# A first attention that turns its score maxima in halves, and a second one whose projections stand at other steps

### Which function is being tuned?

```python
# layer 0 (in its block): q and k with a rotary half, v from the latent, causal
q = (x @ Wq).reshape(b, t, H, D).transpose(0, 2, 1, 3)
ckv = x @ Wkva
kv_latent, k_rope = (ckv[:, :, :R], ckv[:, :, R:])
...
att = jnp.einsum('bhqd,bhkd->bhqk', q, k) / jnp.sqrt(jnp.float32(D))
att = jnp.where(mask, att, jnp.float32(-jnp.inf))
att = jax.nn.softmax(att, axis=-1)
y = jnp.einsum('bhqk,bhkd->bhqd', att, v)
# layer 1: 16 heads of 8, no mask
query = qt_c + qt_r
key = kt_c + kt_r
attn = jnp.einsum('bhqd,bhkd->bhqk', query, key) / scale
attn = jax.nn.softmax(attn, axis=-1)
out = jnp.einsum('bhqk,bhkd->bhqd', attn, value)
```

### What does the change do?

First attention: maxima are settled, turned, copied and placed per half of the queries (`h = 2n + c`), a group's first half before step 9 of the group before and its second half before its own step 2 (3 in group 0). Score steps of the first half wait for the first row, those of the second half for the second. The units of a group are spread over its steps 1 to 12; the first group's scores begin after 20 units instead of 43, and the other 23 units of its lead are emitted in its first three steps. The keys' and queries' low parts of the lead move in order; the sums are fetched ahead of the placing of the second half, and inverted a quarter into the group instead of half.

Second attention: the projections stand at steps 1, 3, 9 and 11 (they stood at 2, 5, 8 and 11), the keys ("ka") ahead of the shared product ("ct"); the first output item at step 2 instead of 5; the swap of rows by DMA and GpSimd's first mixing (`mix_turn`) are issued earlier.

```diff
-    NQ, NOB, NB, PR, LEAD, NFIRST = 3, 6, 3, 4, 8, 6
+    NQ, NOB, NB, PR, NFIRST = 3, 6, 3, 4, 6
...
+    NORM_AT = FIRST
+
+
+    def turn_steps(n):
+
+        return {3 if n == 0 else 2: 2 * n + 1, NI - 3: 2 * n + 2} if n + 1 < NGR else {2: 2 * n + 1}
...
-    def max_units(n):
-        return [("max", n, qt, p, lo, min(CH, (qt + 1) * 128 - lo)) for qt in range(KT) for p in range(2)
-                for lo in range(0, (qt + 1) * 128, CH)]
+    def max_units(n, halves=range(2)):
+        return [("max", n, qt, p, lo, min(CH, (qt + 1) * 128 - lo)) for c in halves for qt in range(c * KT // 2, (c + 1) * KT // 2)
+                for p in range(2) for lo in range(0, (qt + 1) * 128, CH)]
...
-            out.insert(min(len(out), LEAD + 1 + 2 * k), unit)
+            out.insert(min(len(out), 1 + 2 * k), unit)
...
-    units = max_units(0)
+    units = [("q", 0, p, 0) for p in range(2)] + max_units(0, (0,))
+    units.insert(0, ("k", 0, 0))
+    for k, unit in enumerate([("k", 0, 1), ("q", 0, 0, 1), ("q", 0, 1, 1), ("v", 0)]):
+        units.insert(5 + 2 * k, unit)
+    FIRST_HALF = len(units)
+    TURN_FROM, SCORES_FROM = FIRST_HALF + 2, FIRST_HALF + 5
+    first_parts = {2: (0, 1, 2), 9: (3,), 11: (4,), 13: (5,)}
+    units += max_units(0, (1,))
     for k, unit in enumerate(query_units(1)):
-        units.insert(4 + 4 * k, unit)
-    units = key_units(0) + query_units(0) + units
+        units.insert(SCORES_FROM + 1 + 4 * k, unit)
...
+    emitted_by = {}
+    edges = [(0, 0, 2, SCORES_FROM, phase_from[0])]
+    edges += [(n, 3 if n == 0 else 1, NI if n + 1 < NGR else NI - 1, phase_from[n], phase_from[n + 1]) for n in range(NGR)]
+    for n, first, last, lo, hi in edges:
+        span = [n * NI + k for k in range(first, last + 1)]
+        weight = [STEPS[k % NI][3] + 256 for k in span]
+        total, at, share = sum(cost(u) for u in units[lo:hi]), lo, 0
+        for k, w in zip(span, weight):
+            share += w / sum(weight)
+            while at < hi and sum(cost(u) for u in units[lo:at]) < share * total - 1:
+                at += 1
+            emitted_by[k] = at
+
...
+    order = [("turn", 0)]
+    for n in range(NGR):
+        for i in range(NI):
+            if i in turn_steps(n):
+                order.append(("turn", turn_steps(n)[i]))
+            order += [("s", n, i, p) for p in range(2)]
+    slot = {x: k for k, x in enumerate(order)}
...
-        Q = [sb(f"Q{i}", [128, 2, T]) for i in range(NQ)]
+        Q = [sb(f"Q{i}", [128, 2, 2, CH]) for i in range(NQ)]
...
-            def place_maxima(n):
-                sp.wait_ge(consumed, turn_item(n) + 1)
+            def place_maxima(h):
+                n, c = h // 2, h % 2
+                sp.wait_ge(consumed, slot["turn", h] + 1)
...
                 if n:
+                    fetch_sums(n - 1)
+                place_maxima(2 * n + 1)
+                if n:
                     spread_sums(n - 1)
                 if n + 1 < NGR:
-                    place_maxima(n + 1)
+                    place_maxima(2 * n + 2)
...
-                if i == 0 and p == 0:
-                    pe.wait_ge(summed, turn_of["q", n, 1, 1] + 1)
-                    pe.wait_ge(m_landed[n % 2], 32 * (n // 2 + 1))
+                if kt == 0 and p == 0:
+                    pe.wait_ge(summed, turn_of["q", n, 1, c] + 1)
+                    pe.wait_ge(m_landed[c], 32 * (n + 1))
...
                 for i in range(NI):
-                    if i == TURN_AT and n + 1 < NGR:
-                        turn(n + 1)
+                    if i in turn_steps(n):
+                        turn(turn_steps(n)[i])
...
-            def settle(n):
-                dve.wait_ge(tile_freed, reduced_by[n])
-                if n:
-                    dve.wait_ge(m_turned, n)
-                dve.tensor_tensor(m_neg[:, :, :, :], m_half[:, 0, :, :, :], m_half[:, 1, :, :, :], ALU.min).then_inc(m_ready, 1)
+            def settle(h):
+                tiles = slice(h % 2 * KT // 2, (h % 2 + 1) * KT // 2)
+                dve.wait_ge(tile_freed, reduced_by[h])
+                if h >= 2:
+                    dve.wait_ge(m_turned, h - 1)
+                dve.tensor_tensor(m_neg[h % 2][:, :, :, :], m_half[:, 0, :, :, tiles], m_half[:, 1, :, :, tiles], ALU.min).then_inc(m_ready, 1)
...
-                    if u == (phase_from[n] + phase_from[n + 1]) // 2:
+                    if u == (3 * phase_from[n] + phase_from[n + 1]) // 4:
                         invert(n - 1)
                 if u == len(units) - 2:
                     invert(NGR - 1)
                 take(u)
-                if 2 <= turn_of.get(units[u], 0) < NFIRST:
-                    part_first(turn_of[units[u]] - 2)
-                if units[u][0] == "max" and tile_of[u] + 2 == reduced_by[units[u][1]]:
-                    settle(units[u][1])
+                for r in first_parts.get(u, ()):
+                    part_first(r)
+                if units[u][0] == "max" and tile_of[u] + 2 in ends:
+                    settle(ends[tile_of[u] + 2])
...
@@ -997,13 +1011,13 @@
     HALF = NPAIR // 2
     LEAD, TURNS, INVERT_AT = 8, (6, 14), 8
     NB, PR, NBUF, NOB, NLOAD, MIX = 3, 4, 4, 7, 12, 16
-    PROJECT = [(x, c) for x in ("ct", "ka", "x", "y") for c in range(2)]
+    PROJECT = [(x, c) for x in ("ka", "ct", "x", "y") for c in range(2)]
     AT = {}
     for b in range(1, B):
         for k, (x, c) in enumerate(PROJECT):
-            AT[(b - 1) * NG + k // 4, 2 + 3 * (k % 4)] = (x, b, c)
+            AT[(b - 1) * NG + k // 4, (1, 3, 9, 11)[k % 4]] = (x, b, c)
     for b in range(B - 1):
-        AT[(b + 1) * NG + 2, 5] = ("out", b, 0)
+        AT[(b + 1) * NG + 2, 2] = ("out", b, 0)
         AT[(b + 1) * NG + 3, 2] = ("out", b, 1)
...
                 place_maxima(n, 1)
+                if n % NG < 2 and n // NG + 1 < B:
+                    sp.wait_ge(consumed, item[("ka", "x")[n % NG], n // NG + 1, 1] + 1)
+                    swap_rows(sp, S, 1 - n % NG)
                 if n:
                     spread_sums(n - 1)
                 if n % NG == 1 and n // NG + 1 < B:
-                    sp.wait_ge(consumed, item["x", n // NG + 1, 1] + 1)
-                    swap_rows(sp, S, 0)
                     keep_parts(sp, S, n // NG + 1, 1, mixed, n // NG * MIX + MIX // 2)
                 if n % NG == 2 and n // NG + 1 < B:
                     keep_parts(sp, S, n // NG + 1, 0, mixed, n // NG * MIX + MIX)
@@ -1108,9 +1123,6 @@
                     load(n + 2)
                 if n + 1 < NGR:
                     place_maxima(n + 1, 0)
-                if n % NG == 0 and n // NG + 1 < B:
-                    sp.wait_ge(consumed, item["ka", n // NG + 1, 1] + 1)
-                    swap_rows(sp, S, 1)
...
+                if kind == "ka" and b >= 2:
+                    pe.wait_ge(shifted, b - 1)
                 if kind == "ct":
-                    if b >= 2:
-                        pe.wait_ge(shifted, b - 1)
...
             for n in range(NGR):
                 b = n // NG + 1
-                if n % NG == 1 and b < B:
-                    mix_turn(pool, S, b, 1, mixed, (b - 1) * MIX)
...
                 split(2 * n + 1)
                 if n % NG == 3 and n >= 2 * NG - 1:
                     join(n // NG - 1)
+                if n % NG == 0 and b < B:
+                    mix_turn(pool, S, b, 1, mixed, (b - 1) * MIX)
```

More of the change, by code:

```diff
@@ L563, in latent_scores @@
         if unit[0] == "max":
-            reduced_by[unit[1]] = tiles
+            reduced_by[2 * unit[1] + unit[2] // (KT // 2)] = tiles
     v_tile = {unit[1]: t for unit, t in zip(units, tile_of) if unit[0] == "v"}
     out_tile = {unit[1]: t for unit, t in zip(units, tile_of) if unit[0] == "out"}
-    def emitted(n, i):
[L571 to L589, removed]
+    emitted_by = {}
[10 more added lines that the diff above has]
+            emitted_by[k] = at
+    def emitted(n, i):
+        return emitted_by.get(n * NI + i, SCORES_FROM)
+    order = [("turn", 0)]
[5 more added lines that the diff above has]
+    slot = {x: k for k, x in enumerate(order)}
     sums0 = nc.dram_tensor("sums0", [NGR, HG, T], F32).ap()
@@ L615, in latent_scores @@
         masked = [sb(f"masked{i}", [128, CH], BF16) for i in range(NB)]
-        m_half, m_neg = sb("m_half", [128, 2, 2, 2, KT]), sb("m_neg", [128, 2, 2, KT])
-        m_row = [sb(f"m_row{i}", [4 * KT, 128]) for i in range(2)]
+        m_half, m_neg = sb("m_half", [128, 2, 2, 2, KT]), [sb(f"m_neg{c}", [128, 2, 2, KT // 2]) for c in range(2)]
+        m_row = [sb(f"m_row{c}", [2 * KT, 128]) for c in range(2)]
         ps_st = [ctx.enter_context(nc.psum_tensor(f"l_ps_st{i}", [128, 2, CH], F32)) for i in range(2)]
@@ L638, in place, with fetch_sums @@
             p = units[u][2]
-            return Q[x % NQ][:, p, cols], Qh[x % 2][:, p, cols], Ql[x % 2][:, p, cols]
+            return Q[x % NQ][:, units[u][-1], p, :], Qh[x % 2][:, p, cols], Ql[x % 2][:, p, cols]
         @block.sync
         def _(sp):
-            def place_maxima(n):
```

(76 more changed lines are left out.)

1 line of the change is left out of this document (removed).

### What does the profiler show before the change?

One profiled execution on the slowest core, in us unless ns is written; L12 is line 12 of the kernel. 1 busy time (PEld: TensorE's weight loads), 2 busy tenths in 40 slices (PEclk: granted clock), 3 DMA queues, 4 the chain that ended last, 5 costly groups with the idle time before them and its releaser, 6 DMA issues. The chain is left out here.

```text
span 2244.6 us, 32882 instructions
## 1 busy us (share of the span) xinstructions
PE 1875.0 (84%) x12121; PEld 681.8 (30%) x12121; DVE 1455.9 (65%) x3072; ACT 1106.2 (49%) x1366; POOL 652.2 (29%) x794
## 2 busy tenths in 40 slices
PE   5645679999999999999569968888888888887888
PEld 3213223333333333333243321211211121122556
DVE  2865556666566656654134578999889889983353
ACT  2413124444444444445313327777777778875422
POOL 0000533544465545442120401511510611101042
PEclk9858569999999999999869979999999999999789
DMA  2000000000000000000021100111111111100414
GB/s 89 29 0 1 0 1 12 12 12 12 11 12 21 12 12 12 12 12 15 18 84 47 66 1 26 49 62 37 49 45 44 59 40 36 40 12 11 150 32 132
DMA packets 58572, 74.51 MB, mean 33 GB/s; under 512 B 23832, under 2 KB 40088, under 8 KB 58284
## 3 DMA queue, kind: packets, MB, share of 16 engines
q1 hardware_dynamic: 56556, 67.67, 9.5%
q0 software_dynamic: 1280, 2.62, 0.4%
q10 hardware_dynamic: 576, 2.10, 0.2%
HBM read 50.50 MB, written 17.01 MB: 30 GB/s over the span
## 5 line engine op out<-in xcount | busy, mean ns | idle before, releaser
L1447 DVE TENSOR_REDUCE h_m_half<-h_ps_max 128x1 f32<-128x512 f32 x1024 | 636.0, 681 | 72.7 <-PE h_ps_max L1161 70.7
L1333 ACT ACTIVATE h_P<-h_ps_st 128x1024 f32<-128x1024 f32 x512 | 496.6, 1022 | 110.8 <-PE h_ps_st L1177 107.9
L828 ACT ACTIVATE l_P<-l_ps_st 128x1024 f32<-128x1024 f32 (+3 forms) x384 | 306.7, 809 | 339.6 <-PE l_ps_st L735 338.2
L735 PE MATMUL l_ps_st<-l_Q,l_K 64*128 64x512 f32 (+3 forms) x1536 | 329.7, 510 | 0.0
L912 DVE CUSTOM_DVE_ANT_0 l_masked<-l_ps_t,l_mask 128x384 bf16<-128x384 f32 (+3 forms) x512 | 230.2, 487 | 111.6 <-PE l_ps_t L693 111.1
L1161 PE MATMUL h_ps_max<-h_K,h_Q 48*128 48x512 bf16 x1024 | 204.5, 395 | 87.2 <-DVE h_m_half L1447 84.7
L1187 PE MATMUL h_ps_o<-h_P,h_V 128*9 128x512 f32 x2048 | 269.4, 598 | 0.7 <-ACT h_P L1333 0.5
L915 DVE TENSOR_REDUCE l_m_half<-l_ps_t 128x1 f32<-128x512 f32 x256 | 164.8, 685 | 105.8 <-PE l_ps_t L693 103.9
L881 POOL TENSOR_SCALAR_AFFINE_SELECT l_P<-l_P 128x256 f32<-128x256 f32 x256 | 102.4, 406 | 418.2 <-ACT l_P L828 417.9
L1177 PE MATMUL h_ps_st<-h_Q,h_K 51*128 51x512 bf16 x1024 | 169.6, 383 | 24.0 <-DMA h_Q<-h_m_row 11.5
L693 PE MATMUL l_ps_t<-l_Kh,l_Qh 64*128 64x512 bf16 (+3 forms) x768 | 133.3, 342 | 59.2 <-DVE l_m_half L912 43.0
(11 more groups left out here) (353 smaller groups left out, 2339.0 us busy)
## 6 DMA issues: line engine op xcount, KB each, us to landing
l_inv<-inverse_sums SPq DMA_DIRECT2D x64, 128.0 KB, 2.7
h_inv<-inverse_sums SPq DMA_DIRECT2D x60, 128.0 KB, 2.7
y_rows<-zero SPq DMA_DIRECT2D x8, 512.0 KB, 4.9
h_b<-h_a SPq DMA_DIRECT2D x32, 128.0 KB, 2.0
c_W<-in_W SPq DMA_DIRECT2D x16, 256.0 KB, 5.6
c_back<-y_rows SPq DMA_DIRECT2D x16, 256.0 KB, 5.3
k_parts<-h_parts SPq DMA_DIRECT2D x4, 768.0 KB, 3.8
h_K<-k_parts SPq DMA_DIRECT2D x32, 96.0 KB
```

Of the source, the lines that this page charges most:

```text
L735: last = pe.matmul(ps_st[x % 2][:, a, 0:w], K[n // NG % 2][rows, kt * 128:(kt + 1) * 128], Q[n % NQ][rows, p, q0:q0 + w], start=True, stop ...
L828: act.activation(P[e % PR][:, :, 0:w], ps_st[item(n, i, p) % 2][:, :, 0:w], ACT.Exp, scale=0.125).then_inc(consumed, 1)
L1333: act.activation(P[e % PR][:, :, :], ps_st[x % 2][:, :, :], ACT.Exp, scale=1.0 / 12.0).then_inc(consumed, 1)
L1447: dve.tensor_reduce(m_half[:, half, 2 * p + a, qt:qt + 1], ps_max[:, t % NB, :], AX.X, ALU.max, negate=True)\
```

### How long did it take before?

| | us |
|---|---|
| median of 3 runs | 2255.51 (2254.28 to 2257.41) |
| profiled execution, its own time | 2246.3 |
| span of the profiled execution | 2244.6 |
| PE busy | 1875.0 (84%) |
| DVE busy | 1455.9 (65%) |
| ACT busy | 1106.2 (49%) |
| POOL busy | 652.2 (29%) |

### What did the forecast say?

The prediction took TensorE as the limit in the first attention except its lead, and VectorE in the second. It summed 2255.5 - 21 (lead) - 6 (turns) - 5 (second attention) = 2223.5 us, predicting 2224 us, between 2206 and 2242.

### Faster or slower?

The kernel now needs 1.7% less time.

The changed kernel takes 2220.56 us (median of 4 runs, 2215.72 to 2221.94) beside 2254.9 us before: ratio 0.9834, 95% interval 0.9812 to 0.9856. The medians lie 34.3 us apart; the ratio says 37 us, with an interval of 32 to 42. The prediction said 2224 us.

A forecast was written before the change was run, and what follows sets the result against it.

The forecast's parts named there:

- The lead, forecast 21 us: Start of the first attention: first scores near 268 us, 43 us earlier, less about 22 us for left-over units; net 21 us less.
- left-over units: Lead units moved beside the first score steps: some 27 us of TensorE at half clock, about 22 us there with VectorE's part.
- Three projections instead of six ahead of the maxima: First attention's lead: fewer projections, with only the first half's eight maxima units before the turn, bring first scores 43 us earlier.
- The rest beside the first steps: First attention: units left over from the lead are not saved but cost about 22 us beside the first score steps.
- the clock rising with the scores: Condition of the lead's net 21 us: TensorE's clock rises once scores run, as it did before.
- The turns, forecast 6 us: First attention: TensorE's 9.8 us wait for settled maxima in 12 turns goes, some 4 us come back; net 6 us less.
- the cost of the added turns, 4 us: First attention: fifteen more turns and ScalarE copies give some 4 us back.
- The second attention, forecast 5 us: Groups with projections: VectorE idles 5.9 us against 1.7 without, 25 us over six groups; 5 us less from moving projections.
- only their collision with the turn goes: Second attention: the projections' own TensorE time stays, only their clash with the turn is removed; 5 us less.
- The other side, 2271 us: First attention: second half's row 3 us late in each of 16 groups, 48 us TensorE idling; chance of slower 0.04.

### Why was the prediction right, and which step of it was not?

The main cause is the start of the first attention, 21.5 of the 38 us that the marks show. The work there is cut into units, each a piece of a group's maxima or a projection of keys, queries or values. Before, 43 units ran ahead of the first scores: 35 for group 0 and the queries of group 1, and the first 8 units of group 1's maxima. The granted clock was 0.50 (1.2 GHz) from 241.4 to 316.5 us. After, 20 units run ahead, and the clock has a mean of 0.81 over the same time. Group 0 was finished 25.6 us earlier (340.2 instead of 365.8 us). Of that 4.1 us are lent, not saved: the eight units of group 1 now run later, and the last three groups are that much longer. Net 21.5 us.

**The lead, forecast 21 us, measured 21.5.** The first scores were forecast at 268 us and came at 268.6, 43.3 us earlier. Of these the forecast gave 22 us back, for 23 left-over units beside the first steps. 21.8 us were given back, but not all there: only 15 of the 23 units run beside the first three steps (17.7 us until group 0 was finished), the other 8 are those of group 1, which make the last three groups 4.1 us longer. For TensorE's time in the 23 units at half clock the forecast took 27 us; the timeline before gives about 30. So the sum is right, partly by luck. Its reasons hold unequally:

- Three projections instead of six ahead of the maxima: with the old order of preparations put back into the changed kernel, group 0 ended 2.5 us later only. The 9 us by which the second maxima unit starts earlier (241.4 instead of 250.7 us) are mostly given back, as each projection between the maxima then takes 2.1 us of TensorE at 1.2 GHz.
- The rest beside the first steps: with the 15 units put back ahead of the scores, group 0 ended 7.7 us later; 4.5 us of that may be ScalarE's queue. Between 3 and 8 us, not the bulk.
- The other 17.9 of the 25.6 us are there even with those 15 units ahead of the scores. In that kernel the last maxima unit of group 0 starts 8.4 us earlier than before (288.5 instead of 296.9 us). 2.5 us of that are the order of the preparations; the other 6 go with the clock, whose mean from 240 to 290 us was 0.72 instead of 0.51. This is an estimate from the two runs, not a run of its own.
- From that unit to the first scores it took 15.1 us before, for the turn of the whole group's maxima and the eight units of group 1, and 0.8 us there, as the row of the first half had been turned at 263 us; 4.5 us of it were lost again in a wait for the first exponential. The eight units cost less than the 12 us that they stand in: the row had landed at 303.2 us, so the scores could have started 8.7 us earlier at most. The prediction counted these units, but as beside the first steps.
- The clock was priced in the forecast for the left-over units alone (27 us at half clock, 14 at full). It matters in the lead itself: in the kernel before, with only throwaway matmuls added that kept TensorE at 2.4 GHz, group 0 ended 11.8 us earlier (10.9 by the other profile of the same first attention), a wide unit of maxima taking 1.62 us instead of 2.26. These parts do not simply add up, since a shorter lead has less time to gain from a higher clock. Nor do the scores alone bring the clock back: with the 15 units ahead of the scores it had a mean of 0.91 from 270 to 280 us, ahead of any score. The prediction's condition, the clock rising with the scores, held: 0.51 from 260 to 270 us, 0.83 in the next 10 us and 1.00 from 280 us on.

The Trainium skill, page "TensorE: Matmul & The Clock Gate", section "A second HAM failure mode: psum-queue depth-cycling", tells of a kernel in which TensorE pauses often between groups of matmuls, as it cycles through its PSUM banks, and whose clock goes up and down for it. This kernel's lead agrees in part: with three PSUM tiles that VectorE has to free, TensorE was busy 34.8 of the 50 us from 250 to 300 us, and the clock did not go up and down but stayed at 0.50; it was at 0.97 over these 50 us once added matmuls filled the pauses.

**The turns, forecast 6 us, measured 8.5.** TensorE waited 9.8 us for the settled maxima in 12 turns; with the halves settled earlier it waits 2.2 us, once. An ordinary group became 0.74 us shorter, of three of 51.7 us one became 0.7 and two 1.3 us shorter, two of 55.6 us not at all; over groups 1 to 12 that is 8.5 us. The term that the forecast got wrong is the cost of the added turns, 4 us: there are sixteen of them (it counted fifteen), and the waits that went, 7.6 us, with the 8.5 us gained leave nothing for it. That the turns give these 8.5 us is argued from the waits: the units of a group are spread differently too and the sums are fetched and inverted earlier, and no run has one of these without the others.

**The second attention, forecast 5 us, measured 8.3.** This is the step that failed in its mechanism: "only their collision with the turn goes". With the projections put back at their old steps in the changed kernel, the groups concerned took 45.4 instead of 44.9 us, 1.4 us in all. The rest, about 7 us, came from what SyncE's queue carries just ahead of the next group's row of maxima, which the prediction didn't weigh. TensorE's waits for such rows to land fell from 11.5 us (9 times) to 3.7 (3 times). Before, thirteen DMAs of split keys and queries stood 0.3 to 2.0 us ahead of the row in three groups, and it landed 2.3 to 4.5 us after its last issue; with the swap of rows issued earlier they left the queue 3.6 us ahead of it or more, and it landed after 1.0 us. The size had been taken from VectorE's idling in the first group with projections and in one without, 5.9 and 1.7 us. These read 5.9 and 2.1 us in the kernel after, though the projections have moved: they never measured what the change removed. The gain lies in three other groups, the second with projections of each batch, 45.4 or 44.9 us long instead of 46.3 to 49.5. The kernel with the change of the second attention alone took 2248.9 us beside 2256.2 (ratio 0.9979, 0.9959 to 1.0), and its second attention was 7.7 us shorter by the marks.

The Trainium skill, page "DMA: Bandwidth & Descriptors", section "Queues, rings and completion order", says that each DMA engine takes the descriptors of a ring in order. The trace agrees: with the last of thirteen DMAs issued 0.3 us ahead of a row of maxima, that row landed 4.5 us after its last issue and was waited for 3.2 us; with 3.6 us between them it landed after 1.0 us and was not waited for.

**The other side, 2271 us** (every group 3 us late for the second half's row): TensorE waited 1.3 us, twice, for landed rows in the whole first attention. Two steps between turn and use were enough.

The sum of the forecast, 32 us, and the 34.3 us between the medians agree within 3 us, partly by luck: in the second attention a mechanism of 5 us was worth 1.4, and an unseen one about 7. By the marks the parts measured 21.5, 8.5 and 8.3 us, 38 in all, 6 more than forecast.

### What carries over to other kernels?

Look at the granted clock of a stage before pricing its overlap: here TensorE alternated with VectorE through a few PSUM tiles at half speed, and a higher clock made the alternation itself quicker. A filler of work that is thrown away is a cheap test of that, if it is narrower than the pause that it fills. Count the units of a lead from the kernel's own list: here the 43 held eight that belong to the next group, and these came back at the end. And when items are moved in a schedule, follow each one into the DMA queue: here the projections' steps mattered little (1.4 us), and how close their copies stood ahead of a small, urgent row in SyncE's queue mattered more (about 7 us).

### What did the runs show of the hardware that was not expected?

TensorE's clock stayed at its lower level through a whole stretch of work with pauses. Before, two pauses of 6.7 and 6.8 us ended at 243.4 and 250.7 us; from there to 300 us no pause was longer than 1.7 us and TensorE was busy 34.8 of 50 us, but it was granted 0.50 throughout. With the pauses filled by matmuls of 128x256 it was granted 0.97 and 1.00 at 43.1 of 50 and 20.3 of 22 us busy (rows of the kernel with the light filling; its scores start at 302.3 us):

```profile
240.00:290.00 50.00, 43.08 (x215) 17.39 (x213) 35.64 (x102) 5.04 (x8) 25.76 (x20) 0.97 0.00 1
290.00:312.00 22.00, 20.29 (x124) 7.93 (x125) 14.98 (x52) 6.08 (x8) 5.32 (x7) 1.00 0.01 2
```

So TensorE's added busy time (43.4 instead of 34.8 us from 250 to 300 us) made the lead shorter, not longer. With matmuls of twice the width and one behind every unit (71.4 of the 72 us from 240 to 312 us busy) the gain was gone.

Nor is a filler or a score needed for the clock to come back. From 270 to 280 us, before and with the whole lead ahead of the scores in the changed kernel's order of preparations, nothing but units of the lead runs:

```profile
270.00:280.00 10.00, 7.64 (x33) 1.86 (x32) 6.56 (x19) 0.63 (x1) 5.50 (x5) 0.50 0.00 0
```

```profile
270.00:280.00 10.00, 6.30 (x36) 1.54 (x36) 7.75 (x22) 0.63 (x1) 4.59 (x4) 0.91 0.00 0
```

What made the clock rise there and not before is not shown.

The second thing is how much a small transfer can lose behind larger ones of its queue: a row of maxima, issued 0.03 us after its data was ready, landed 1.0 us after its last issue where the last of thirteen larger DMAs (most of 32 or 96 KB, the row's own four of 3 KB) had been issued 3.6 us or more ahead of it, and 2.3, 3.4 and 4.5 us after it where that was 2.0, 0.9 and 0.3 us.
